# A channel-mixing feed-forward layer with its mix, squares and norms on ScalarE

**Profile.** The page is one execution under the profiler, slowest core; times in us unless marked ns, Lnnn a source line. Parts: engine busy times, 40 slices in busy tenths (PEclk is TensorE's granted clock), DMA queues, the critical chain, the costliest instruction groups (busy, mean ns, idle before and its releaser), DMA issues.

```text
span 1558.4 us, 31281 instructions
## 1 busy us (share of the span) xinstructions
PE 1349.4 (87%) x11522; PEld 1128.0 (72%) x11522; DVE 956.0 (61%) x2173; ACT 625.9 (40%) x1167; POOL 555.3 (36%) x609
## 2 busy tenths in 40 slices
PE   6899999999778988889787766589998889987997
PEld 4677787877667877778666554468887677766997
DVE  5764828376577666676558776756664455543674
ACT  3161624336344343434455442125552265542222
POOL 0260525327574454555625442411110031110233
PEclk9899999999989999999978776899997999995998
DMA  5100000020100000000230000000000000000000
GB/s 196 55 1 1 15 0 13 1 88 1 68 15 0 15 1 1 14 1 1 50 122 2 1 0 1 1 1 16 24 17 1 0 15 15 13 1 1 14 13 28
DMA packets 15684, 32.04 MB, mean 21 GB/s; under 512 B 4184, under 2 KB 11104, under 8 KB 14304
## 3 DMA queue, kind: packets, MB, share of 16 engines
q1 hardware_dynamic: 15584, 30.73, 5.6%
HBM read 28.62 MB, written 2.10 MB: 20 GB/s over the span
## 4 chain that ended last, share of the span: by engine, by line
issue 26%; PE 18%; DVE 10%; POOLq 6%; POOL 4%; DVEq 3%; ACT 3%; ACTq 0%
PE s_pair L941 4%; PE d_bank L941 3%; PE a_bank L941 3%; PE t_pair L941 3%; POOLq L797 2%; POOLq L899 2%; DVE work_k L1841 1%; PE s_pair L1094 1%; DVE xn L1664 1%; PE t_pair L1102 1%; POOL rstds L790 1%; DVE work_q L1573 1%; POOLq L878 1%; DVE x L1849 1%; PE a_bank L1149 1%
## 5 line engine op out<-in xcount | busy, mean ns | idle before, releaser
L1738 DVE TENSOR_REDUCE cmxs<-s_pair 128x8 f32<-128x1024 f32 x96 | 117.2, 1221 | 67.3 <-PE s_pair L1094 65.6
L1102 PE MATMUL t_pair<-work_q,work_k 32*128 32x128 f32 x1536 | 154.5, 320 | 0.0
L1094 PE MATMUL s_pair<-work_k,work_q 32*128 32x256 f32 x768 | 117.3, 426 | 36.1 <-DVE cmxs L1738 19.8
L1102 PEld LDWEIGHTS t_pair<-work_q,work_k 32*128 32x128 f32 x1536 | 129.4, 207 | 2.4
L811 POOL TENSOR_TENSOR work_k_r<-work_k,work_k_r 128x512 fp32r<-128x512 f32 x56 | 77.0, 1375 | 149.0 <-ACT work_k_r L1476 149.0
L790 POOL TENSOR_TENSOR rstds<-nv,minus_half 128x4 f32<-128x4 f32 x31 | 32.3, 1041 | 256.5 <-DVE nv L1650 256.4
L1094 PEld LDWEIGHTS s_pair<-work_k,work_q 32*128 32x128 f32 x768 | 76.0, 202 | 51.9 <-issue 36.0
L840 POOL TENSOR_TENSOR prob<-prob,rden 128x512 f32<-128x512 f32 x64 | 66.5, 1039 | 99.4 <-DVE rden L1755 98.8
L1476 ACT ACTIVATE work_k_r<-work_k 128x512 fp32r<-128x512 f32 x56 | 35.4, 632 | 142.5 <-DVE work_k L1841 142.5
L1099 PE MATMUL t_pair<-c_hi 12*128 12x128 bf16 x768 | 89.7, 230 | 1.8 <-ACT c_hi L1400 1.6
L1841 DVE TENSOR_TENSOR work_k<-d_bank,work_q 128x512 f32<-128x512 f32 x49 | 33.8, 689 | 88.8 <-PE d_bank L941 56.2
(11 more groups left out here) (548 smaller groups left out, 4353.9 us busy)
## 6 DMA issues: line engine op xcount, KB each, us to landing
ctxT<-in_ctxT SPq DMA_DIRECT2D x12, 512.0 KB, 3.4
w_ffn<-in_w SPq DMA_DIRECT2D x3, 1024.0 KB, 6.9
w_ffn<-in_w SPq DMA_DIRECT2D x1, 2304.0 KB, 8.3
work_v<-in_ctx SPq DMA_DIRECT2D x4, 512.0 KB, 3.9
w_ffn<-in_we SPq DMA_DIRECT2D x1, 2048.0 KB
out<-x SPq DMA_DIRECT2D x4, 512.0 KB, 3.0
x<-in_x SPq DMA_DIRECT2D x1, 1536.0 KB, 19.8
w_ffn<-in_w SPq DMA_DIRECT2D x1, 1536.0 KB, 6.7
```

Source lines behind the costliest of these rows:

```text
L1094: mm_s = pe.matmul(s_pair[:, e, f * 256:(f + 1) * 256].rearrange("p (e k) -> p e k", e=2), qT[strip(r), f, seq], kTm[strip(r), f, :, seq], ...
L1102: mm_t = pe.matmul(t_pair[:, e, m * P:(m + 1) * P], kTm[strip(r), f, m % 2, seq_t], qT[strip(r), f, seq_t], start=False, stop=True)
L1738: dve.tensor_reduce(cmxs[:, j // 2 % 2, 2 * (j % 2):2 * (j % 2) + 2, :], s_pair[:, :, :].rearrange("p e (m k) -> p e m k", m=4), AX.X, ALU.max
```

**Starting point.**

- time, median of 3 runs: 1559.54 us (1555.98 to 1559.91)
- the profiled execution, its own time: 1560.19 us
- its span: 1558.4 us
- TensorE busy: 1349.4 us (87%)
- VectorE busy: 956.0 us (61%)
- ScalarE busy: 625.9 us (40%)
- GpSimd busy: 555.3 us (36%)
- phase 3, from the first k product to the next phase's first transpose: 966.34 to 1041.38 us

**Reference program.**

```python
def _L1_ffn_ref(x, W_r, W_k, W_v, mu_r, mu_k):        # x is already normalised
    x_prev = concatenate([zeros((B, 1, C)), x[:, :-1, :]], axis=1)
    xr = mu_r * x + (1.0 - mu_r) * x_prev
    xk = mu_k * x + (1.0 - mu_k) * x_prev
    r = sigmoid(einsum('btc,dc->btd', xr, W_r))
    k_act = square(relu(einsum('btc,dc->btd', xk, W_k)))
    return r * einsum('btc,dc->btd', k_act, W_v)

x = x + tanh(g_ffn[1]) * _L1_ffn_ref(layernorm(x), ...)
```

**Change tried.**

- kact: ScalarE squares, in place of VectorE.
- mix: ScalarE writes mu*x for all tokens into the buffer, and VectorE adds (1-mu)*x_prev onto it. GpSimd's diff is gone. xr and xk have two buffers each in the attention weights' room, by the parity of the group.
- ln: in phase 3 ScalarE makes xn as rstd*x + shift, with the shift -mean*rstd from VectorE.
- The output norm of the last group: ScalarE subtracts the mean and multiplies by the root, and GpSimd keeps the scale and the shift (four operations in place of eight).
- The order of the stages in all four parts is new.

```diff
--- before.py
+++ after.py
@@ -164,7 +164,7 @@
         turn = turned(following) if following < 8 else []
         if phase == 2:
             before = {}
-            ahead = {0: [("ln", 0), ("ln", 1)], 1: [("ln", 2)], 2: turn, 3: [("diff",), ("ln", 0, 1), ("ln", 1, 1)],
+            ahead = {0: [("ln", 0), ("ln", 1)], 1: [("ln", 2)], 2: turn, 3: [("ln", 0, 1), ("ln", 1, 1)],
                      5: [("mix",), ("ln", 2, 1)]}
             ahead = ahead if turn else {}
         else:
@@ -236,19 +236,18 @@
             order += [("ys" if e % 2 and e < NE0 - 1 else "y", e, half) for half in range(2)]
         return order + [("side",)]
     if phase == 3:
-        more = part != "last"
-        ln = [("ln", 0), ("ln", 1), ("ln", 2)]
+        ln = [("ln", k) for k in range(3)]
         tail = [("tail", k, 0) for k in range(8)]
-        affine = [("affine", k, half, 0) for k in range(4) for half in range(2)]
+        k, r, vv = ([(name, 0), (name, 1)] for name in ("k", "r", "vv"))
+        k += [("kact",)]
         if part == "first":
 
-            return (tail[0:2] + [("k", 0), ("k", 1)] + turned(3) + tail[2:3] + [("diff",)] + affine
-                    + [("r", 0), ("r", 1), ("kact",), ("mix",)] + ln + [("vv", 0), ("vv", 1)])
+            return (k + tail[0:2] + turned(3) + r + [("mix",)] + tail[2:3] + [("norm",)] + [("affine", j, half, 0) for j in (1, 3) for half in range(2)] + ln[0:2] + vv + ln[2:3] + tail[3:4])
         if part == "second":
-            return ([("k", 0), ("k", 1)] + turned(3) + [("diff",)] + tail[3:8] + [("r", 0), ("r", 1), ("kact",), ("mix",)]
-                    + [("vv", 0), ("vv", 1), ("oqt", 0), ("woq", 0, 0), ("woq", 1, 0)] + ln)
-        return ([("ln", 0), ("ln", 1)] * more + [("k", 0), ("k", 1)] + turned(3) * more + [("diff",)] * more
-                + [("r", 0), ("r", 1), ("kact",)] + [("ln", 2)] * more + [("mix",)] * more + [("vv", 0), ("vv", 1)])
+            return (k + tail[4:5] + turned(3) + tail[5:7] + r + [("mix",)] + tail[7:8] + [("oqt", 0)] + vv + [("woq", 0, 0), ("woq", 1, 0)] + ln)
+        if part == "loop":
+            return k + r + turned(3) + vv[0:1] + [("mix",)] + vv[1:2] + ln
+        return k + r + vv
 
     turn, lg, ln = turned(following)[0:2], [("lg",)], [("ln", k) for k in range(3)]
     gates, split = gate(following), [("split",)]
@@ -521,9 +520,8 @@
         we3_hi = attn_r[:, 0:KT * E3 * D]
         we3_lo = ffn_r[:, at - KT * E3 * D:at]
         we3_parts = [v.rearrange("p (k e f) -> p k e f", k=KT, e=E3) for v in (we3_hi, we3_lo)]
-        xr = work_q[:, 0:KT * GT].rearrange("p (k n) -> p k n", k=KT)
-        xk = work_q[:, 1024:1024 + KT * GT].rearrange("p (k n) -> p k n", k=KT)
-        diff = work_v[:, 2048:2048 + KT * GT].rearrange("p (k n) -> p k n", k=KT)
+        xr, xk = ([w_attn[:, (2 + 2 * parity_ + j) * 1024:(3 + 2 * parity_ + j) * 1024].rearrange("p (k n) -> p k n", k=KT)
+                   for parity_ in range(2)] for j in range(2))
         krelu = work_k[:, 0:KT * GT].rearrange("p (k n) -> p k n", k=KT)
         kact = work_k[:, 1024:1024 + KT * GT].rearrange("p (k n) -> p k n", k=KT)
         rgate = region["probT"][:, 0:GB * D].rearrange("p (b f) -> p b f", b=GB)
@@ -573,6 +571,8 @@
         cmx = sb("cmx", [P, 4, 4])
         cmxs = sb("cmxs", [P, 2, 4, 4])
         csm = sb("csm", [P, 4, 4])
+        one_less = csm[:, 0:2, 0:KT]
+        shift, shift_t = csm[:, 2, :], csm[:, 3, :]
         mx = sb("mx", [P, GB])
         sm = sb("sm", [P, GB])
         rden = sb("rden", [P, 4, 4])
@@ -631,7 +631,7 @@
         v_ones = sem("v_ones")
         mix_ready, kact_ready = sem("mix_ready"), sem("kact_ready")
         coef_ready = sem("coef_ready")
-        diff_ready = sem("diff_ready")
+        mix_scaled, shift_ready, tail_normed = sem("mix_scaled"), sem("shift_ready"), sem("tail_normed")
         qs_ready = sem("qs_ready")
         tail_mean, tail_read = sem("tail_mean"), sem("tail_read")
         tail_rstd, tail_affine = sem("tail_rstd"), sem("tail_affine")
@@ -663,6 +663,10 @@
         def sequence(st, b, n):
 
             return ((ATT[st.phase] - 1) * NG + st.i + n) * GB + b
+
+        def side_of(st, n):
+
+            return ({"first": 0, "second": 1, "loop": 0, "last": 1}[st.part] + n) % 2
 
         def both(st):
 
@@ -881,12 +885,6 @@
                         pool.tensor_copy(mid, rest)
                         pool.drain()
                         pool.tensor_tensor(low_, rest, mid, ALU.subtract).then_inc(cm_ready, 1)
-                    elif stage == "diff":
-
-                        v = lambda z: z[:, :, :].rearrange("p k (b n) -> p (k b) n", b=GB)
-                        pool.wait_ge(a_done, st.a("xt", 1, 1) + 1)
-                        pool.tensor_tensor(v(diff)[:, :, 1:P], v(xnT)[:, :, 1:P], v(xnT)[:, :, 0:P - 1], ALU.subtract
-                                           ).then_inc(diff_ready, 1)
                     elif stage == "exs":
                         add_aside(st, stage, at, side, scaled_out, side_ready)
                     elif stage == "qx":
@@ -902,6 +900,8 @@
                             pool.tensor_tensor(o2, o_tok[:, two], mvt[:, two, 0:1].to_broadcast(shape), ALU.subtract
                                                ).then_inc(tail_read, 1)
                         elif k == 1:
+                            if ph == 3:
+                                pool.wait_ge(tail_normed, 1)
                             if half == 0:
                                 pool.wait_ge(w_in["rows"], 16 * 4)
                             pool.tensor_tensor(o2, o2, rows[:, 0].unsqueeze(1).to_broadcast(shape), ALU.mult)
@@ -1268,7 +1268,7 @@
                         bank = open_a(st, *key)
                         if f == 0:
                             pe.wait_ge(mix_ready, st.i + 1)
-                        product(bank[:, :], [(late3["wk1"][:, kt, f * P:(f + 1) * P], xk[:, kt, :]) for kt in range(KT)]
+                        product(bank[:, :], [(late3["wk1"][:, kt, f * P:(f + 1) * P], xk[side_of(st, 0)][:, kt, :]) for kt in range(KT)]
                                 ).then_inc(a_full, st.a_inc(*key))
                     elif stage == "r":
 
@@ -1276,7 +1276,7 @@
                         bank = open_a(st, *key)
                         for b in range(2):
                             n = (2 * half + b) * P
-                            mm = product(bank[:, b * D:(b + 1) * D], [(xr[:, kt, n:n + P], late3["wr1"][:, kt, :])
+                            mm = product(bank[:, b * D:(b + 1) * D], [(xr[side_of(st, 0)][:, kt, n:n + P], late3["wr1"][:, kt, :])
                                                                      for kt in range(KT)])
                         mm.then_inc(a_full, st.a_inc(*key))
                     elif stage == "vv":
@@ -1478,6 +1478,32 @@
                         ins = act.activation(silu[:, at[0] % 2, :], bank[:, :], ACT.Silu)
                     elif stage == "k":
                         ins = act.activation(krelu[:, at[0], :], bank[:, :], ACT.Relu)
+                    elif stage == "kact":
+
+                        act.wait_ge(a_done, st.a("k", 1) + 1)
+                        act.activation(kact[:, :, :], krelu[:, :, :], ACT.Square).then_inc(kact_ready, 1)
+                    elif stage == "mix":
+
+                        act.wait_ge(a_done, st.a("xt", 1, 1) + 1)
+                        for kt in range(KT):
+                            for j, z in ((1, xk), (0, xr)):
+                                ins = act.activation(z[side_of(st, 1)][:, kt, :], xnT[:, kt, :], ACT.Copy,
+                                                     scale=cols[:, j, kt:kt + 1])
+                            ins.then_inc(mix_scaled, 1)
+                    elif stage == "norm":
+
+                        act.wait_ge(tail_rstd, NG)
+                        for b in range(GB):
+                            ins = act.activation(o_norm[:, b, :], o_tok[:, b, :], ACT.Identity,
+                                                 scale=rstdt[:, b:b + 1], bias=shift_t[:, b:b + 1])
+                        ins.then_inc(tail_normed, 1)
+                    elif (stage, *at) == ("ln", 2) and ph == 3:
+
+                        act.wait_ge(shift_ready, st.i + 1)
+                        for b in range(GB):
+                            ins = act.activation(xn[:, b, :], x[:, st.normed, b, :], ACT.Identity,
+                                                 scale=rstd[:, b:b + 1], bias=shift[:, b:b + 1])
+                        ins.then_inc(xn_ready, 1)
                     elif stage == "r":
                         half, = at
                         if half == 0:
@@ -1624,6 +1650,7 @@
                 if ph == 0:
                     dve.wait_ge(x_rest, 16)
                 if (ph, st.part) == (2, "begin"):
+                    ts(one_less, cols[:, 0:2, :], -1.0, 1.0, ALU.mult, ALU.add)
                     dve.tensor_copy(pick[:, :, :], pickf[:, :].unsqueeze(2).to_broadcast([P, 4, P])
```

(32 more changed lines are left out.)

**Outcome.** Run time went up by 0.95%.

| | before | after the change |
|---|---|---|
| time, median of 10 runs | 1555.85 us (1549.79 to 1559.91) | 1568.82 us (1564.04 to 1575.92) |
| ratio to before | | 1.0095, 95% interval 1.0072 to 1.0117 |
| the profiled execution, its own time | 1560.19 us | 1568.80 us |
| its span | 1558.4 us | 1567.1 us |
| VectorE busy | 956.0 us | 941.5 us |

The kernel became slower by almost 1%. The two traces put 7.0 of the 8.7 us between their spans in the layer itself and 1.3 us in the mix ahead of it: from the transpose of the quantised output, 956.70 before and 957.00 after, to the first k product, 9.64 us became 10.95 us. VectorE and GpSimd both lost work, so neither is short of time.

A forecast was written before the change was run, and what follows sets the result against it. The prediction took VectorE's order, not TensorE alone, to set the pace. Terms of +1.4, about -1, about -3 and some +2 us were summed to about -1 us; it forecast 1558.5 us, range 1551 to 1564.

The forecast's parts named there:

- no change: Whole program: time within 0.3% of the kernel before, given chance 0.50; faster 0.30, slower 0.20.
- the second transposes: Second part: transpose, at 990.45 before, comes about 1.5 us later because ScalarE normalises after GpSimd's shorter scale and shift.
- The mix ahead of the layer: Just before the layer: this mix waits for ScalarE and costs about 1.4 us.
- The first mix: First part of the layer: its mix ends about 1 us earlier.
- The 8.86 us wait: Second group's value product: its wait behind the square does not go but gets a new owner.
- near 1005: Second group's value product: forecast start on the trace clock, against 1003.83 before.
- The third part's mix: Third group: mix comes about 3 us earlier, since k and r products now run before the transpose.
- ScalarE gives some 2 us back: Last group: ScalarE must normalise before the k product can be squared, losing some 2 us.
- The strongest way to slower: Second group: transpose relay idles TensorE over 6 us; r and v at half clock cost 2 us each, giving 1564 us.
- 16 normalising operations: VectorE: three normalisations taken away, 16 of whose operations took 5.5 us.
- over 10 us: VectorE: busy time taken away by the change, though little of it lies where the new end is set.
- the 0.60 us of an xnT copy: ScalarE's four scaled copies for the mix: each taken as near 0.6 us, the duration of an xnT copy.

The follow-up runs named there:

- six experiments: Six kernels, each the changed kernel with work reordered in one engine's or several engines' lists, or with output norm, xn or both moved back; ratios 0.9987 to 1.0047.
- first set of experiments: Four edits of the changed kernel: GpSimd's root moved ahead, output norm back, xn back, both back; ratios to before 1.0024, 0.9989, 1.0011, 0.9987.

**Why the prediction was wrong.**

The forecast was no change: 1558.5 us, in a range of 1551 to 1564. The kernel took 1568.82 us, 1.0095 times the time before.

In the traces 7.0 of the 8.7 us between the two spans lie in the layer, from its first k product to the next phase's first transpose (75.0 us before, 82.1 after), and 1.3 us in the mix ahead of it. Counted from one group's k product to the next one's, the first part of the layer gained 1.4 us, the second lost 5.0, the third 0.6 and the last 2.8.

The main cause that the runs show is the order of ScalarE's list. The change put the normalisation of a coming group's xn on ScalarE at the end of each part, ahead of the next part's ReLU and square. That normalisation waits for statistics, a root on GpSimd and a refinement on VectorE, and ScalarE takes its list in order, so a finished k product stood unread behind it: in the last part ScalarE idled 9.07 us, normalised from 1041.22, and read a k product that had begun at 1035.76 only at 1043.20; the last value product waited 2.60 us for the square. With the normalisations moved behind the square and everything else left alone, the layer took 76.1 us in place of 82.1, nearly all of it gained in the third and the last part, and the program 1553.25 us, 0.9989 times the kernel before (0.9961 to 1.0017). Moving them back to VectorE gave a layer of 75.0 us.

The second cause, nearly as large, is the output norm, which the change split over VectorE, ScalarE and GpSimd, with VectorE's half of the root behind the mix. It makes most of the 5.0 us of the second part: with the output norm back on GpSimd and its root ahead of the mix, the second part took 29.6 us, against 33.4 with the change and 28.4 before, and the program 1557.25 us, 0.9989 times the kernel before (0.9966 to 1.0012). That run undid the split and the place together; the place alone gave back little, as the point on the second transposes says. As each of the two moves alone brought the program back to the time before, within the noise, the share of each in the program's 13.0 us is not shown.

Point by point:

- *The mix ahead of the layer waits for ScalarE and costs 1.4 us.* Right: 1.3 us.
- *The first mix ends about 1 us earlier.* Right: the second k product came 15.5 us after the first in place of 16.9.
- *The 8.86 us wait of the second group's value product does not go, it gets a new owner.* Right: TensorE waited 7.00 us for the quantised output, whose transpose now stands just ahead of that product. The product itself was forecast near 1005 and came at 1010.86, late mostly by what the next step missed. Here too VectorE held ready work behind a wait: it idled 5.48 us for ScalarE's half of the mix until 1004.93, with the quantisation, whose inputs were written by 999.45, behind it. This wait of 7.0 us stood in all six experiments too, as none of them moved the quantisation; what moving it would give is not shown.
- *The second transposes (those in the second part) come about 1.5 us later, as ScalarE normalises after a shorter scale and shift.* Mis-sized: they came 6.2 us later on the clock of the trace, 4.6 us later from the first k product. The sum left out a wait. GpSimd's half of the output norm's root was ready, but VectorE's half of it stood behind the mix, for which VectorE idled 11.45 us; so GpSimd's scale began after 16.29 us idle, and the root for the second transposes stood behind it. With the output norm back on GpSimd and its root ahead of the mix, the transposes came 23.7 us after the first k product (28.7 with the change, 24.1 before). With the same work moved ahead in the lists alone, they came at 26.6, but the mix was later by 2.8 us, and the third k product came only 0.5 us earlier.
- *The third part's mix comes 3 us earlier, as k and r run before the transposes.* This step failed: from the third k product to the last, the third part took 18.9 us in place of 18.3, so 0.6 us more and not 3 less. The products did run early, but ScalarE read them only after its normalisation: the third transposes waited 2.17 us for the ReLU to free a bank of PSUM, and the third group's value product ran after the square and took 5.38 us (3.62 before). With the normalisation behind the square the third part took 16.0 us, 2.3 less than before. The list had been read as a list of work, without asking what stands behind a wait on the same engine.
- *ScalarE gives some 2 us back at the last group.* The mechanism was seen and the size was near: 2.8 us, 14.3 in place of 11.4. It was counted only there, not at the third group.
- *The strongest way to slower*, the second group's r and value products at half clock for 1564 us, was only a small part: TensorE did idle 9.53 us, but the r products took 2.94 and 1.89 us (1.89 each before), and the value product 5.30 us (5.33 before).

The sum of the forecast is loose as well. Its terms as written (+1.4, -1, -3 and +2 us) give -0.6, or about +0.2 if one starts from the value product at 1005 in place of 1003.83; "about -1" is a little low, which is not what missed. It also counted 16 normalising operations for three groups, which have 12; VectorE's busy time fell by 14.5 us, so "over 10 us" held all the same.

One duration was too small. ScalarE's copies for the mix were taken at the 0.60 us of an xnT copy, which reads PSUM; they read SBUF, carry a scale for each partition, and took 0.71 us. The Trainium skill, "VectorE: DVE Perf Modes", section "The TRN2 errata — SBUF-src ops pay a fixed extra latency per instruction", lists a larger fixed cost for ScalarE from SBUF (224 cycles) than from PSUM (172). The trace agrees in direction with 0.71 against 0.60 us; how much of that is the scale was not tried apart.

What stays open: the medians are 13.0 us apart, the two spans 8.7. The profiled execution of the kernel before was 4.3 us above its median, so one trace each does not carry the difference. Nor does the program follow the layer. With only GpSimd's root moved ahead of its scale, the layer was 83.2 us long and the program 1.0024 times the kernel before; with both the output norm and xn moved back, the layer was 68.9 us and the program 0.9987 times. The unchanged code behind the layer took 517.0 us in the trace before and 517.1 with the change, and in four of the six experiments 509.4 to 510.5 us. There the granted clock was 0.94, against 0.92 to 0.93 in the other traces. The granted clock of the whole program, averaged over ten runs, was 0.9125 with the change and 0.9180 with ScalarE's list reordered (0.916 in the runs of the kernel before beside it). Whether the gaps in the layer lower the clock in later phases, or chance does, was not separated.

**What to carry to other kernels.**

Before moving work to an engine with idle time, write down what will stand behind it in that engine's list. An operation that waits for a long relay belongs behind all work whose input is ready sooner: here one such move, with no work taken away, was worth 6 us of an 82 us layer. Ask the same of each helper in the relay: here the second half of a root stood behind a waiting mix, and GpSimd idled 16.29 us for it. Then time the program too: a layer that is 6 us shorter in one trace need not show in the median.

**What the runs showed of the hardware.**

- Behind the same waits of TensorE its clock was lower in one trace and not in another. With the change the third transposes waited 2.17 us and the third group's value product 0.53 us more; that stretch ran at a granted clock of 0.82 and the product took 5.38 us. With ScalarE's list reordered the clock there was 1.00 and the product took 3.62 us: of the 2.6 us between the two stretches, 1.8 are this product. But with only the output norm moved ahead of the transposes, the same two waits of 2.17 and 0.53 us stood there, and the product took 3.69 us; the k product behind it took 5.37 us in place of 3.67. So a time of one product from one trace can be off by 1.7 us.
- GpSimd slows tiny operations of VectorE. In the trace with GpSimd's root moved ahead of its scale and shift, these operations of 512 columns ran beside VectorE's refinement of the root, and two operations of 4 columns there took 1.22 and 1.08 us in place of 0.16. One between them, which started between two operations of GpSimd, took 0.17 us. The Trainium skill, "GPSIMD Engine Reference", section "8. Key points", says that GpSimd shares its SBUF interfaces with VectorE and that VectorE's operations with two SBUF inputs contend there; this trace agrees: both slowed operations read two inputs in SBUF (the first reads the same tile twice).
- The time of one kernel and its clock vary together: of the 31 runs of the kernel before in the first set of experiments, those at a granted clock of 0.909 to 0.911 took 1562.2 to 1565.1 us and those at 0.920 to 0.924 took 1551.9 to 1554.4 us. A difference of 6 us in the layer is smaller than this spread.
